# A gated delta layer on one core: the last slots in an order of their own, the later parts of a routed unit one slot on

### What does this kernel compute?

```python
# gated delta layer, 16 heads of 128 (after silu(conv(x @ W)) for q, k, v)
err = jnp.einsum('bhvk,bhk->bhv', S, kt) - vt
S = at[..., None, None] * S - bt[..., None, None] * err[..., None] * kt[:, :, None, :]
o = jnp.einsum('bhvk,bhk->bhv', S, qt)
...
o = (o - mu) * jax.lax.rsqrt(var + 1e-05) * ln_w + ln_b
o = (o * g).reshape(B, T, H * DV)
return o @ Wo

# routed layer
xn = (x - mu) * jax.lax.rsqrt(var + LN_EPS) * ln_gamma + ln_beta
input_sigs = jnp.sign(xf)
cluster_scores = input_sigs @ cluster_sigs.T
best_cluster = jnp.argmax(cluster_scores, axis=-1)
tile_idx = jnp.argmax(jnp.where(in_cluster, tile_scores, -jnp.inf), axis=-1)
x_slice = jnp.take_along_axis(xf, tok_dims, axis=1)
tile_min = jnp.where(onehot, tok_min[None, :], jnp.inf).min(axis=1)
tile_max = jnp.where(onehot, tok_max[None, :], -jnp.inf).max(axis=1)
```

### Which lines change?

From slot 64 on every engine, and the queue of transfers, lists its work in another order. Parts 0 to 2 of a routed unit stay in its slot; parts 3 to 5, and GpSimd's product for the pick, stand in the next slot. Slots 0 to 63 keep their order. `examine` counts its links for the second routed layer in the order in which they are issued. The branch for s < STEPS, left out below, is the old order without the routed parts.

```diff
@@ sync
+                if s < STEPS:
...
+                else:
+                    if nn is not None:
+                        load_b1()
+                    if hn is not None:
+                        load_l()
+                    if ph == 0:
+                        blocks()
+                    if hn is not None:
+                        load_b0(), load_xg(), load_bn()
+                    if nn is not None:
+                        load_m1()
+                    if fn is not None:
+                        load_xv()
+                    if hn is not None:
+                        load_q()
+                    if ph == BATCH - 1:
+                        inverses()
+                    if hn is not None:
+                        load_n(), load_m0()
...
@@ gpsimd
-                if rt:
+                def first_scales():
                     scales(tiles1, rt[0], rt[2])
                     if s == STEPS:
                         pool.memset(tiles1["run_min"][:], 2 * FAR).then_inc(R["cons"], 1)
...
+                else:
+                    eliminate(0)
+                    if f is not None:
+                        add_shifted(4)
+                    if rt:
+                        first_scales()
+                    if f is not None:
+                        add_shifted(5)
+                    eliminate(1)
+                    if n is not None:
+                        powers()
+                    if old:
+                        routed_part(tiles1, *old)
+                    if n is not None:
+                        gated(0), gated(1)
+                    eliminate(2), eliminate(3)
+                    if rt:
+                        add_normed(tiles1, *rt)
 
...
             g, b, w = drained(STEPS + LAG_N)
             scales(tiles1, g, w)
+            routed_part(tiles1, *drained(STEPS + LAG_N - 1))
...
@@ scalar
+                else:
+                    if n is not None:
+                        second_sweep(0)
+                    if f is not None:
+                        tap(4)
+                    if n is not None:
+                        second_sweep(1), second_sweep(2)
+                    if f is not None:
+                        tap(5)
+                    if h is not None:
+                        first_sweep(0)
+                    if n is not None:
+                        updates(1)
+                    if h is not None:
+                        first_sweep(1), first_sweep(2), gate(0), updates(0)
+                    if f is not None:
+                        silu(2)
+                    if h is not None:
+                        state()
+                    if n is not None:
+                        affine(0), affine(1)
+                    if h is not None:
+                        first_out()
+                    if f is not None:
+                        values(0), values(1)
+                    if h is not None:
+                        from_state(), gate(1)
+                    if rt:
+                        signs(tiles1, rt[0], rt[2])
...
@@ vector
+            linked = [0]
+
             def examine(T, g, b, w, part):
 
                 PER = 14
-                c = Chain(dve, R["dv"], past(PER * g))
+                begin = (0, 2, 2, 3, 6, 9)[part]
+                c = Chain(dve, R["dv"], past(PER * g) if T is tiles0 else past(PER * SEQS) + linked[0] - begin)
+                c.n = begin
                 if part == 0:
                     for i in range(w):
...
+                if T is tiles1:
+                    linked[0] += c.n - begin
...
-                rt = drained(s)
+                rt, old = drained(s), drained(s - 1)
 
                 def routed(part):
-                    if not rt:
+                    unit = rt if part < 3 else old
+                    if not unit:
                         return
                     if part == 0:
                         dve.wait_ge(Z["res"], past(STEPS - SEQS + rt[1] + rt[2] // TPS))
...
                             dve.wait_ge(Z["kTp"], past(STEPS))
                             for st in ("st_q", "st_n", "st_l", "st_m"):
                                 dve.wait_ge(Z[st], past(16 * STEPS))
-                    if part == 5 and s == STEPS:
+                    if part == 5 and s == STEPS + 1:
                         dve.wait_ge(R["cons"], past(6))
-                    examine(tiles1, *rt, part)
+                    examine(tiles1, *unit, part)
...
-                if n is not None:
-                    second_sweep(0)
-                routed(0)
-                if n is not None:
-                    second_sweep(1)
...
-                routed(1)
...
-                routed(2)
...
-                routed(3)
-                routed(4)
-                if p is not None:
-                    products(3)
-                if n is not None:
-                    residual()
-                routed(5)
...
+                else:
+                    if n is not None:
+                        second_sweep(0)
+                    routed(0)
+                    if n is not None:
+                        second_sweep(1)
+                    if h is not None:
+                        off_blocks(0)
+                    if f is not None:
+                        conv(4)
+                    if n is not None:
+                        second_sweep(2)
+                    if h is not None:
+                        first_sweep(0)
+                    routed(3)
+                    if f is not None:
+                        conv(5)
+                    if h is not None:
+                        first_sweep(1)
+                    if n is not None:
+                        second_out(), spread()
+                    if h is not None:
+                        first_sweep(2)
+                    if n is not None:
+                        moments_of_out()
+                    routed(4)
+                    if h is not None:
+                        weighted(), off_blocks(1)
+                    if n is not None:
+                        normalise()
+                    routed(1), routed(5)
+                    if h is not None:
+                        second_rhs()
+                    routed(2)
+                    if n is not None:
+                        residual()
 
...
             g, b, w = drained(STEPS + LAG_N)
             dve.wait_ge(Z["res"], past(STEPS))
-            for part in range(6):
-                examine(tiles1, g, b, w, part)
+            old = drained(STEPS + LAG_N - 1)
+            examine(tiles1, g, b, w, 0)
+            examine(tiles1, *old, 3), examine(tiles1, *old, 4), examine(tiles1, *old, 5)
+            examine(tiles1, g, b, w, 1), examine(tiles1, g, b, w, 2)
+            examine(tiles1, g, b, w, 3), examine(tiles1, g, b, w, 4), examine(tiles1, g, b, w, 5)
             extremes(1), splines(1, 0), splines(1, 1)
...
@@ tensor
+                else:
+                    if rear:
+                        second_sweep(0)
+                    if front:
+                        proj_v(0)
+                    if middle:
+                        off_blocks(0)
+                    if rear:
+                        second_sweep(1)
+                    if front:
+                        proj_v(1)
+                    if rear:
+                        second_sweep(2)
+                    if middle:
+                        first_sweep(0)
+                    if rear:
+                        second_update()
+                    if middle:
+                        off_blocks(1), first_sweep(1)
+                    if rear:
+                        second_out()
+                    if middle:
+                        first_sweep(2), proj_g(0), first_update(), proj_g(1), first_out(), state()
+                    if rear:
+                        outT(0), outT(1)
+                    if middle:
+                        keys_on_state(), queries_on_state()
+                    if front:
+                        values(0), values(1)
+                    if rear:
+                        project_out(0), project_out(1)
```

More of the change, by code:

```diff
@@ L558, in store_n @@
                     sp.dma_start(k_dram[p], knw[:]).then_inc(Z["st_n"], 16)
[L560 to L579, removed]
-                if p is not None:
[L581 to L587, removed]
+                if s < STEPS:
+                    if hn is not None:
+                        load_b0()
+                    if pn is not None:
+                        load_xk()
+                    if hn is not None:
[7 more added lines that the diff above has]
+                    if hn is not None:
+                        load_m0(), load_q()
+                    if nn is not None:
[3 more added lines that the diff above has]
+                    if hn is not None:
+                        load_bn(), load_xg()
+                    if p is not None:
+                        store_l(), store_n()
+                    if pn is not None:
+                        load_decays()
+                    if p is not None:
```

(267 more changed lines are left out.)

56 lines of the change are left out of this document (14 added, 42 removed).

### What did one profiled run look like?

The page is one execution under the profiler, slowest core; times in us unless marked ns, Lnnn a source line. Parts: engine busy times, 40 slices in busy tenths (PEclk is TensorE's granted clock), DMA queues, the critical chain, the costliest instruction groups (busy, mean ns, idle before and its releaser), DMA issues.

```text
span 3410.0 us, 60847 instructions
## 1 busy us (share of the span) xinstructions
PE 2961.2 (87%) x19872; PEld 2453.6 (72%) x19888; DVE 2508.1 (74%) x6373; ACT 2089.2 (61%) x4556; POOL 1798.8 (53%) x1913
## 2 busy tenths in 40 slices
PE   4999999745689999999999999999999999866763
PEld 3777777624468878888788887888888888655552
DVE  4566666574568878888788887887878878777766
ACT  2566556423457767777677776777777777544431
POOL 1111111133666767667676676766767667564332
PEclk9999999867889999999999999999999999977875
DMA  2000000013566565665656666566565665522211
GB/s 91 1 0 0 0 0 0 3 45 94 142 190 196 165 196 149 191 191 167 195 145 195 192 164 193 151 193 192 163 194 148 196 192 162 157 69 86 69 33 49
DMA packets 572120, 422.73 MB, mean 124 GB/s; under 512 B 228691, under 2 KB 475219, under 8 KB 571734
## 3 DMA queue, kind: packets, MB, share of 16 engines
q1 hardware_dynamic: 571862, 419.51, 42.3%
HBM read 276.39 MB, written 143.01 MB: 123 GB/s over the span
## 4 chain that ended last, share of the span: by engine, by line
PE 70%; DVE 12%; POOL 10%; ACT 4%; issue 3%; DMA 1%; SPq 0%; DVEq 0%; POOLq 0%; ACTq 0%
PE bank L1847 21%; PE bank L1898 14%; PE bank L1992 6%; PE bank L1697 5%; PE bank L1878 4%; PE bank L1903 4%; POOL oT L766 4%; PE bank L1672 3%; PE bank L1609 3%; PE bank L1682 3%; DVE acc L1433 2%; POOL acc L733 2%; PE bank L1886 1%; POOL inv L750 1%; PE bank L1982 1%
## 5 line engine op out<-in xcount | busy, mean ns | idle before, releaser
L733 POOL TENSOR_TENSOR acc<-acc,shifted 128x510 f32<-128x510 f32 x384 | 563.7, 1473 | 555.9 <-DVE acc L1433 554.9
L1433 DVE SCALAR_TENSOR_TENSOR acc<-bank,conv_w,acc 128x254 f32<-128x254 f32 (+1 forms) x1536 | 627.3, 470 | 73.0 <-ACT acc L960 68.2
L958 ACT ACTIVATE shifted<-bank,conv_w 128x255 f32<-128x255 f32 x768 | 367.1, 478 | 242.5 <-issue 214.6
L1847 PE MATMUL bank<-x_k,w_kq 128*128 128x256 f32 x2048 | 495.1, 386 | 6.6 <-DMA x_k<-xT_scratch 5.5
L960 ACT ACTIVATE acc<-bank,conv_b,conv_w 128x256 f32<-128x256 f32 x768 | 440.2, 573 | 0.0
L1847 PEld LDWEIGHTS bank<-x_k,w_kq 128*128 128x128 f32 x2048 | 372.6, 191 | 72.8 <-issue 27.4
L750 POOL TENSOR_TENSOR inv<-inv,outer 128x30 f32<-128x30 f32 (+14 forms) x480 | 302.6, 630 | 37.6
L1878 PE MATMUL bank<-kq 128*128 128x256 f32 x1024 | 274.0, 417 | 30.0 <-ACT kq L970 27.7
L1992 PE MATMUL bank<-w_o,oT 128*128 128x256 f32 x1024 | 258.9, 398 | 45.9 <-POOL oT L766 45.9
L1992 PEld LDWEIGHTS bank<-w_o,oT 128*128 128x128 f32 x1024 | 198.5, 199 | 91.5 <-issue 49.8
L650 POOL TENSOR_TENSOR frs<-fvar,half_neg 128x2 f32<-128x2 f32 (+1 forms) x27 | 20.6, 764 | 448.5 <-DVE fvar L1153 448.5
(11 more groups left out here) (235 smaller groups left out, 6496.7 us busy)
## 6 DMA issues: line engine op xcount, KB each, us to landing
abc<-decay_scratch SPq DMA_DIRECT2D x64, 512.0 KB, 5.9
L_scratch<-LM SPq DMA_DIRECT2D x64, 512.0 KB, 3.3
M_scratch<-LM SPq DMA_DIRECT2D x64, 512.0 KB, 6.4
q_scratch<-kq SPq DMA_DIRECT2D x64, 512.0 KB, 6.7
LTm<-L_scratch SPq DMA_DIRECT2D x64, 512.0 KB, 4.5
MTm<-M_scratch SPq DMA_DIRECT2D x128, 256.0 KB, 4.3
kqm<-q_scratch SPq DMA_DIRECT2D x64, 512.0 KB, 4.1
k_scratch<-knw SPq DMA_DIRECT2D x64, 258.0 KB, 4.8
```

The costliest lines, as they stand in the source:

```text
L733: pool.tensor_tensor(dst, dst, shifted[:, u % 2, :, 1:], ALU.add).then_inc(Z["sumk" if u < 4 else "sumv"], 1)
L958: act.activation(shifted[:, u % 2, i % 2, 1:], pj[:, 0:SEQ - 1], ACT.Copy, scale=conv_w[:, kind, bass.ds(head, 1), TAPS - 2:TAPS - 1].rear ...
L1433: dve.scalar_tensor_tensor(out=acc[:, kind, i, t:], in0=pj[:, 0:SEQ - t], scalar=wcol, in1=acc[:, kind, i, t:], op0=ALU.mult, op1=ALU.add) ...
L1847: mm = pe.matmul(dst[:, i * SEQ:(i + 1) * SEQ], w[:, k, head * DK:(head + 1) * DK], x[:, k, :], start=(k == 0), stop=(k == CT - 1))
```

### How long did it take before?

| | |
|---|---|
| median of 3 runs | 3418.53 us (3415.76 to 3811.71) |
| the profiled execution's own time | 3411.89 us |
| its span | 3410.0 us |
| TensorE (PE) busy | 2961.2 us (87%) |
| VectorE (DVE) busy | 2508.1 us (74%) |
| ScalarE (ACT) busy | 2089.2 us (61%) |
| GpSimd (POOL) busy | 1798.8 us (53%) |
| mean granted TensorE clock | 0.935 of full speed |

### Did it help?

Faster: a run takes 1.7% less time than it did.

The changed kernel takes 3357.67 us (median of 4 runs, 3356.15 to 3362.64), the kernel before beside it 3417.15 us (median of 4). The ratio is 0.9831 with a 95% interval of 0.9811 to 0.985, so 57.7 us less by the ratio and 59.5 us by the medians. One of the four runs of the kernel before took 3811.71 us, a slow one, and stays out of the ratio. That is 1.7% faster, within 2% as forecast; the predicted 3374 us was 16 us too high.

A forecast was written before the change was run, and what follows sets the result against it. No engine is full in the last slots; VectorE's queue order and the serial chain of small products bound them. Terms 24 + 8 + 9 + 4 - 2 = 43 us off 3410 us, so 3374 us predicted, range 3342 to 3402 us.

The forecast's parts named there:

- within 2%: Whole kernel: the changed time stays within 2% of the time before; chance 0.80.
- The bound: From slot 64 on: no engine is full; VectorE's queue order and the serial chain of small products set the pace.
- The wide slots: Slots with two routed sequences: four lose 4.51 + 1.59 = 6.1 us each for signs and pick, 24 us together.
- VectorE's busy time of 31.37 us: Slot with two routed sequences: no arithmetic goes away, so 31.37 us stays a floor under its 42.5 us.
- The first slot: Slot 64: loses 8 us, since it no longer holds the last routed parts at all.
- the slots behind: After the wide slots: three of 34.3 us lose 3 us each (9), the last two 2 us each (4).
- The final unit: Behind the last slot: it has its predecessor's parts before it and becomes 2 us longer.
- the output product's later place on TensorE: Changed slots: the output product leaves the front of TensorE's queue; no size given.

### Why was the prediction right in direction and 16 us too high?

**The main cause, shown.** VectorE takes its work in a fixed order, and in each of the last slots the routed layer's late parts stood in it, some with inputs that had not arrived, ahead of small copies that TensorE's sweep was waiting for. With these parts moved to the next slot and the delta layer's own order kept, the ten slots took 336.1 us instead of 383.0 us in the profiled execution, 46.9 of the change's 61.2 us, and the kernel 3380.43 us instead of 3419.19 us by the medians. That kernel also had the normalised input's second part and the signs later in their slot, which was not taken apart. The new order of the delta layer's work alone gave 18.0 us in the slots and 3397.01 us. The two sum to 64.9 us against 61.2 us, so they hardly overlap.

**The bound.** The forecast said that no engine is full in the last slots and that the order in VectorE's queue and the chain of small products set the pace. That held for the kernel before: TensorE's idle time before the sweep's second step, summed over the starts of slots 65 to 68, fell from 31.7 to 9.3 us. The new order alone left it at 31.6 us, and moving only the pick and the running extremes, the tail of VectorE's slot, took it to 8.9 us. It does not hold for the kernel after: VectorE is busy 166.09 of 181.0 us in the wide slots.

**The wide slots: right size, partly by luck.** The forecast took 6.1 us (4.51 us for the signs, 1.59 us for the pick) off each of four slots with two routed sequences, 24 us. They fell by 4.2, 6.6, 5.7 and 7.2 us, 23.7 us. But the forecast also held VectorE's busy time of 31.37 us for fixed, and in the second of these slots it rose to 37.46 us while its idle time fell from 11.1 to 1.1 us: more waiting went away than forecast, and about 6 us came back as longer instructions. Nor is the wait for the signs by itself the price. With the late extremes (part 5) and the pick's product moved alone, that wait stayed at 23.8 us over five slots and the wide slots fell by 0.5 to 4.3 us each, yet the kernel gained 25 us; it took the move of the scores and the choice as well to get the other 17.9 us of the wide slots. With the new order alone the wait for the signs was gone, and the five wide slots gained only 4.7 us. The first slot was put at 8 us and fell by 10.3 us.

**The step that failed: the slots behind, mis-sized by half.** The forecast gave slots 69 to 71 3 us each (9 us in all), taking each at 34.3 us where they took 36.7, 34.3 and 36.2 us, and the last two 2 us each (4 us). They fell by 5.1, 6.2 and 8.1 us (19.4 us) and by 4.2 and 3.7 us (7.9 us): 27.3 us for a term of 13 us. The slots together gave 61.2 us where the forecast had 45 us, and these 14.3 us are nearly all of the 16.2 us between. The forecast had not priced two things there. First, a narrow slot had the same stall as a wide one in small: 4.08 us for the signs, 0.68 us for the pick and 4.80 us of TensorE behind the tail. Moving the parts alone took 11.6 us off the three slots and 6.9 us off the last two. Second, the forecast gave the placing of the value convolution between the sweep's steps no term at all. With that alone undone in the new order the slots took 344.1 us instead of 321.7 us, 8.0 us of it in slots 69 to 71 and 14.8 us in the wide ones, and the kernel 3381.55 us; the new order alone took 11.2 us off slots 69 to 71.

**The rest of the sum.** The final unit was put at 2 us longer; the stretch behind the slots grew by 2.9 us. The forecast's 43 us off the 3418.5 us before give 3375.5 us, 1.5 us more than the 3374 us that it names.

**Open.** The runs with only the routed parts moved scatter over 15 us (3369.58 to 3384.89), so the parts' share of the 59.5 us is 38.8 us by the medians, and 46.9 of 61.2 us by the profiled slots; which of the two is nearer wasn't settled. What the output product's later place on TensorE gives, which the forecast named without a term, was not tried alone. How much of the gain the higher clock of TensorE gives by itself was not tried. Why the profiled execution after is 9.0 us late before the changed slots is open.

### What carries over to other kernels?

In a software pipeline with in-order engines, look at the tail's slots by themselves: an instruction that waits for another engine's fresh result can go one slot later, where its input is old, and the engine then does its small copies for the next matmul first. The length of a wait on one engine is not what it costs: look at what stands behind it and who waits for that. When filler work (here the value projection) goes between the steps of a serial chain, check that the copies of that chain stay ahead of it on the other engines as well. Here the filler placed early in the old order gained nothing (9 us lost by the medians), and in the whole new order it was worth 22 us of slots; that the late off-diagonal copies make the difference is argued from the timeline and was not tried alone. When idle time is squeezed out of VectorE beside a busy GpSimd, expect part of it to come back as longer instructions.

### What did the runs show of the hardware?

**VectorE instructions grew beside GpSimd's.** Slots 64 to 68 show VectorE busy 154.44 us before and 166.09 us after with 432 and 426 instructions, and slots 69 to 71 show 73.67 and 84.72 us with 241 and 240. The timeline of the kernel after, VectorE and then GpSimd in slot 67:

```profile
3079.77 2.09 DVE L1253 SCALAR_TENSOR_TENSOR comp<-csc,comp 128x256 f32<-128x256 f32 x1
...
3087.85 2.00 DVE L1262 TENSOR_REDUCE xs<-pick 128x16 f32<-128x1024 f32 x1
...
3091.27 2.58 DVE L1269 TENSOR_TENSOR smax<-far,tmax 128x256 f32<-128x256 f32 x1
```

```profile
3079.40 2.18 POOL L777 COPY invT<-inv 128x1024 f32<-128x1024 f32 x1
...
3088.56 2.51 POOL L787 TENSOR_TENSOR oT<-oT,gT 128x512 f32<-128x512 f32 x2 [3.21 <-ACT oT L1068]
3091.01 2.56 POOL L682 TENSOR_TENSOR stream<-stream,z 128x1024 f32<-128x1024 f32 x1
```

The subtraction that makes smax took 2.58 us and ended within 0.3 us of GpSimd's addition that it overlapped. Before the change the five of this size took 0.41 or 0.42 us, after it 0.79 to 2.58 us; the four of half the size in slots 70 to 73 went from 0.28 us to 1.35 or 1.36 us. The choice's second step took 2.09 us beside GpSimd's copy, 0.42 to 0.72 us in the wide slots before. The reduction for xs, which has one input, took 2.00 us beside GpSimd's product (1.99 to 2.06 us in the wide units) and 1.94 us before. The Trainium skill's page "SBUF — State Buffer", section "Who interferes with whom", says that a VectorE instruction with two SBUF inputs contends with a GpSimd one that reads SBUF, since its second input comes through a shared read interface, and that tensor_reduce on trn2 never contends. These three pairs agree with it, the third within 0.1 us. That all of the added 11.7 and 11.1 us is of this kind was not tried.

**TensorE's clock rose as its gaps closed.** In slots 64 to 68 the granted clock was 0.79 before, 0.86 with only the routed parts moved, 0.83 with only the delta layer's work in its new order and 0.89 after both; in slots 69 to 71 it was 0.86, 0.93, 0.91 and 0.98. The levels are 1.2 and 2.4 GHz. Each of the fourteen groups of eight products for the off-diagonal blocks (LTm, BDN) in slots 65 to 71 took 2.07 or 2.08 us before; after, thirteen took 1.05 or 1.06 us and one 1.92 us. With only the routed parts moved, which leaves the order of TensorE's work as it was, eight of fifteen such groups took 1.16 us. So removing waits also shortened work that nobody had changed. In the close of the routed layer it stayed at 0.53 in both.
